# Routed expert tiles: down products three tiles behind, both pairs of transposes adjacent, other buffer counts

**Trace summary.** The page is one execution under the profiler, slowest core; times in us unless marked ns, Lnnn a source line. Parts: engine busy times, 40 slices in busy tenths (PEclk is TensorE's granted clock), DMA queues, the critical chain, the costliest instruction groups (busy, mean ns, idle before and its releaser), DMA issues. The chain is left out here.

```text
span 1215.2 us, 17746 instructions
## 1 busy us (share of the span) xinstructions
PE 1143.1 (94%) x5842; PEld 950.5 (78%) x5842; DVE 700.6 (58%) x1547; ACT 441.7 (36%) x874; POOL 435.3 (36%) x436
## 2 busy tenths in 40 slices
PE   5999999999999998389999879999999999999997
PEld 4877778787878786289998757878788888888876
DVE  4336353635363635566675656767676768675753
ACT  3332232232323231144453435344434344453421
POOL 0222232313131322086775434344434344432232
PEclk9999999999999999589999989999999999999999
DMA  5010101010110000165555321121212121201010
GB/s 214 1 32 23 46 9 48 5 48 10 43 31 22 14 23 5 37 188 149 153 164 144 96 72 48 35 70 35 71 35 69 35 69 31 74 18 35 1 35 18
DMA packets 52493, 68.56 MB, mean 56 GB/s; under 512 B 5840, under 2 KB 44496, under 8 KB 52432
## 3 DMA queue, kind: packets, MB, share of 16 engines
q1 hardware_dynamic: 45904, 49.94, 13.0%
q0 software_dynamic: 6528, 17.83, 5.6%
HBM read 45.74 MB, written 22.02 MB: 56 GB/s over the span
## 5 line engine op out<-in xcount | busy, mean ns | idle before, releaser
L825 POOL TENSOR_TENSOR p_hl<-p_s,p_hh 128x512 fp32r<-128x512 f32 x64 | 84.1, 1315 | 352.0 <-ACT p_hh L584 352.0
L675 DVE TENSOR_TENSOR p_s<-p_s,p_pair 128x512 f32<-128x512 f32 x64 | 44.0, 687 | 150.8 <-ACT p_s L579 149.7
L1953 POOL TENSOR_TENSOR p_cl<-p_s,p_ch 128x512 fp32r<-128x512 f32 (+1 forms) x48 | 67.9, 1416 | 159.7 <-ACT p_ch L1728 159.7
L579 ACT ACTIVATE p_s<-p_pair 128x512 f32<-128x512 f32 x64 | 38.3, 599 | 233.7 <-PE p_pair L107 233.7
L1826 DVE TENSOR_TENSOR p_s<-p_s,p_pair 128x512 f32<-128x512 f32 (+1 forms) x96 | 65.3, 685 | 87.1 <-ACT p_s L1723 84.0
L1953 POOL TENSOR_TENSOR p_ml<-p_mx,p_mh 128x512 fp32r<-128x512 f32 (+1 forms) x48 | 66.1, 1380 | 101.1 <-ACT p_mh L1733 101.0
L105 PE MATMUL p_pair<-w_xl,w_wh 128*128 128x512 f32 x256 | 102.2, 399 | 0.0
L106 PE MATMUL p_pair<-w_xh,w_wl 128*128 128x512 f32 x256 | 101.3, 396 | 0.0
L107 PE MATMUL p_pair<-w_xh,w_wh 128*128 128x512 f32 x256 | 101.1, 395 | 0.0
L1403 POOL DMA_INDIRECT p_xg<-h,w_tile_tokens x72 | 71.5, 993 | 76.6 <-POOLq L376 36.3
L1723 ACT ACTIVATE p_s<-p_pair 128x512 f32<-128x512 f32 (+1 forms) x96 | 57.2, 596 | 99.6 <-PE p_pair L107 98.0
(11 more groups left out here) (350 smaller groups left out, 3284.2 us busy)
## 6 DMA issues: line engine op xcount, KB each, us to landing
y<-p_yb SPq DMA_DIRECT2D x72, 128.0 KB, 2.2
p_stage<-w SPq DMA_DIRECT2D x36, 121.5 KB, 2.8
w_xraw<-xT SPq DMA_DIRECT2D x8, 512.0 KB, 3.8
h<-p_rows SPq DMA_DIRECT2D x8, 512.0 KB, 3.2
w_h_xc<-x SPq DMA_DIRECT2D x8, 512.0 KB, 4.7
x<-w_h_xc SPq DMA_DIRECT2D x8, 512.0 KB, 3.0
p_yo<-x SPq DMA_DIRECT2D x8, 512.0 KB, 3.9
out<-p_yo SPq DMA_DIRECT2D x8, 512.0 KB, 2.9
```

What stands on the lines that cost most here:

```text
L579: nc.scalar.activation(s[:, c % 2, :], pair[c % 2][0][:, :], ACT.Silu).then_inc(s_done, 1)
L675: nc.vector.tensor_tensor(s[:, c % 2, :], s[:, c % 2, :], pair[c % 2][1][:, :], ALU.mult).then_inc(h_done, 1)
L825: nc.gpsimd.tensor_tensor(hl[:, c % RING, :], s[:, c % 2, :], hh[:, c % RING, :], ALU.subtract).then_inc(h_lo, 1)
L1953: nc.gpsimd.tensor_tensor(out, a, b, ALU.subtract).then_inc(sem, 1)
```

**Timings so far.**

| what | us |
|---|---|
| median of three executions (1214.58 to 1216.29) | 1216.19 |
| the profiled execution / its span | 1217.12 / 1215.2 |
| TensorE matmuls busy in the span | 1143.1 (94%) |
| VectorE busy in the span | 700.6 (58%) |
| first and last start of a transpose into `ph` (72 tiles) | 525.2 and 692.3 |
| TensorE busy, 545 to 600 us (granted clock 1.00) | 53.98 of 55.00 |
| TensorE busy, 650 to 698 us (granted clock 1.00) | 42.41 of 48.00 |
| two successive starts of the `ph` transposes, steady stretch | 582.40 and 584.53 |
| one tile's down matmuls start / the `ph` transposes behind them | 581.59 / 582.40 |
| TensorE waits at the barrier to phase_3 | 5.1 |

**Computes.**

```python
probs = softmax(h @ Wr)                      # 8 experts
topk_w, topk_idx = top_k(probs, 2)           # weights renormalised
for e in range(8):
    g, u = h @ Wg[e], h @ Wu[e]              # 256 -> 176
    y[e] = (silu(g) * u) @ Wd[e]             # 176 -> 256
out = sum_e combine[e] * y[e]
x = x + out
```

**Change tried.** Before, TensorE's order in iteration n is gate and up of tile n, transposes of gathered rows n+2, down of tile n-2, transposes of gated rows n-1. The change makes it gate and up of n, down of n-3, transposes of gated rows n-1, transposes of gathered rows n+2. The split gated rows get three buffers, the gathered rows five in place of six. ScalarE and VectorE take the gated rows' split ahead of the gathered rows' split, and VectorE copies the down product out ahead of both. `start` and `place` get no memory of their own but lie in buffers that are free at that time.

```diff
-RX, RY, RH = 6, 3, 2
+RX, RY, RH, RD = 5, 3, 2, 3
...
-        hh, hl = m.sb("hh", [P, RH, 2 * P], F32R), m.sb("hl", [P, RH, 2 * P], F32R)
+        hh, hl = m.sb("hh", [P, RD, 2 * P], F32R), m.sb("hl", [P, RD, 2 * P], F32R)
...
-        start = m.sb("start", [P, npairs])
+        start = head.vt[:, :, :].rearrange("p b s -> p (b s)")[:, 0:npairs]
...
-                for n in range(NT + 2):
-                    if n >= 2:
-                        store(n - 2)
+                for n in range(NT + 3):
+                    if n >= 3:
+                        store(n - 3)
...
                 def turn_hidden(n):
                     pe.wait_ge(hu_done, n + 1)
+                    reach(pe, h_lo, n)
...
                 def down(n, weights):
                     pe.wait_ge(h_lo, n + 1)
-                    out, s = py[:, 0:D], n % RH
+                    reach(pe, y_taken, n)
+                    out, s = py[:, 0:D], n % RD
...
-                for n in range(NT + 2):
+                for n in range(NT + 3):
                     if n < NT:
...
                         gate_up(n, chosen[n][0])
-                    if n + 2 < NT:
-                        turn_x(n + 2)
-                    if n >= 2:
-                        if n == 2:
+                    if n >= 3:
+                        if n == 3:
                             pe.wait_ge(down_lo, 2)
-                        down(n - 2, chosen[n - 2][1])
+                        down(n - 3, chosen[n - 3][1])
                     if 1 <= n <= NT:
                         if n == 1:
                             pe.wait_ge(hid_zero, 1)
                         turn_hidden(n - 1)
+                    if n + 2 < NT:
+                        turn_x(n + 2)
...
# ScalarE
                         silu(n)
+                    if 1 <= n <= NT:
+                        split_hidden(n - 1)
                     if n + 2 < NT:
                         split_x(n + 2)
-                    if 1 <= n <= NT:
-                        split_hidden(n - 1)
...
# VectorE
                         hidden(n)
+                    if n >= 3:
+                        take_y(n - 3)
+                    if 1 <= n <= NT:
+                        split_hidden(n - 1)
                     if n + 2 < NT:
                         split_x(n + 2)
-                    if n >= 2:
-                        take_y(n - 2)
-                    if 1 <= n <= NT:
-                        split_hidden(n - 1)
...
                     if n == 20:
                         dve.wait_ge(piece_lo, HEAD_PIECES)
+                        dve.wait_ge(placed, 6)
                         head.prepare(V)
...
-               "place": m.sb("place", [P, NG * SUB * 2], U32),
...
+        big["place"] = big["expert"][:, :, :].rearrange("p s k -> p (s k)").bitcast(U32)
```

More of the change, by code:

```diff
@@ L1251, in split_hidden @@
                     act.wait_ge(h_turned, n + 1)
-                    reach(act, y_done, n - RH + 1)
-                    nc.scalar.copy(hh[:, n % RH, :], ph[:, 0:2 * P]).then_inc(h_hi, 1)
+                    reach(act, y_done, n - RD + 1)
+                    nc.scalar.copy(hh[:, n % RD, :], ph[:, 0:2 * P]).then_inc(h_hi, 1)
                 act.wait_ge(hid_zero, 1)
@@ L1310, in split_hidden @@
                     dve.wait_ge(h_hi, n + 1)
-                    V.tensor_tensor(hl[:, n % RH, :], ph[:, 0:2 * P], hh[:, n % RH, :], ALU.subtract).then_inc(h_lo, 1)
+                    V.tensor_tensor(hl[:, n % RD, :], ph[:, 0:2 * P], hh[:, n % RD, :], ALU.subtract).then_inc(h_lo, 1)
                 def take_y(n):
@@ L1334, in place @@
                     if part == 3:
-                        V.reduce_sum(start[:, :], own[:, :, :], X).then_inc(placed, 1)
+                        V.reduce_sum(start, own[:, :, :], X).then_inc(placed, 1)
                     if part == 4:
-                        V.tensor_scalar(start[:, :], start[:, :], float(P), None, ALU.mult).then_inc(placed, 1)
+                        V.tensor_scalar(start, start, float(P), None, ALU.mult).then_inc(placed, 1)
                     if part == 5:
-                        V.tensor_tensor(big["place"][:, :], start[:, :], lane, ALU.add).then_inc(placed, 1)
+                        V.tensor_tensor(big["place"], start, lane, ALU.add).then_inc(placed, 1)
                 V.memset(hid[:, :, IM:2 * P], 0.0).then_inc(hid_zero, 1)
```

**After the run.** The edit hardly moved the run time (-0.3%).

| | before | changed |
|---|---|---|
| median, us | 1215.03 (7 executions) | 1211.51 (7 executions) |
| lowest to highest, us | 1213.95 to 1216.36 | 1209.97 to 1212.69 |
| span of the profiled execution, us | 1215.2 | 1209.2 |

The ratio is 0.997, with a 95% interval of 0.9959 to 0.9981: the change makes the kernel 3.5 us faster. The executions of each kernel fall into two groups by their mean granted clock of TensorE, 0.976 to 0.977 and 0.979 to 0.982, the second 1 to 3 us shorter, and of the two that were profiled the one before is of the first group (0.977) and the changed one of the second (0.980).

What follows compares the result with a forecast made beforehand. TensorE, busy 53.98 of 55.00 us in phase_2's steady stretch, was taken to set the pace. The terms 5.9 + 1.5 - 1.0 - 0.4 = 6.0 us saved led to a forecast of 1210.0 us, range 1205.5 to 1214.5.

Steps and rivals of the forecast that it cites:

- The surcharge of transposes: phase_2, TensorE: a matmul behind a transpose pair costs 82 ns extra; making both pairs adjacent saves 72 x 0.082 = 5.9 us.
- The lag of three: phase_2: down matmuls get a whole tile more for the gated rows' split; 1.5 us of TensorE's 3.0 us waits saved.
- One more copy at the end: End of phase_2: one more copy stands there, costing 0.4 us.
- Less slack for the gathered rows: phase_2: gathered rows transposed 0.8 us later, split last; slack falls 2.0 to 0.7 us, long VectorE insertions may cost 1 us.
- The way to a slower kernel: phase_2, VectorE: copy and splits overrun 0.7 us slack in most tiles; 11 us lost, near 1221 us; chance of slower 0.07.
- The later stages only start earlier: Stages after phase_2: they start earlier by the sum of the terms, 6.0 us.

**Why the prediction came near, and which steps of it failed.**

The forecast of 1210.0 us, range 1205.5 to 1214.5, is 1.5 us from the measured 1211.5 us, but in good part by luck. It summed up a gain of 6.0 us from a median before of 1216.2 us (three executions); over seven executions that median is 1215.0 us, and the gain is 3.5 us. The largest term, 5.9 us, was not there. Without it the sum comes to 0.1 us, a time outside the range; about half of the gap is filled by a cost that the prediction did not have.

- **The surcharge of transposes, 5.9 us: wrong.** I took that a matmul behind a pair of transposes costs 82 ns extra, since it lasts 0.36 us where others last 0.28 us, and that putting both pairs together removes one such surcharge for each tile. The duration did fall, from 366 to 285 ns, but the step from tile to tile only from 2.13 to 2.11 us; the 57 steps that are away from the reads and from the stage's first and last tiles became 0.62 us shorter in all. The extra duration was the transposes' own time: a pair now takes 0.22 us from its start to the next pair's, and had taken 0.13 us in front of a matmul. Busy time of overlapping matmuls is not cost; the distance of starts is. With the new order and the old lag of two tiles, the plain steps were 2.11 to 2.14 us.
- **What the prediction did not have: the read of expert numbers, 1.8 us of the gain and the main single cause.** Ahead of each eighth tile TensorE reads a word into a register. The read stands behind its last wait, for VectorE's split of the gated rows. In the kernel before it starts 0.07 us after that split at tiles 8 to 48 and takes 0.31 to 0.75 us there, and 0.8 us follow until the gate product; the matmuls queued behind the wait cover 1.02 us. The change puts the transposes of gathered rows between, so that 1.22 us are covered (the split ends at 582.68 + 0.42 = 583.10, the next gate product starts at 584.33). The reads are shorter too (median 0.43 us instead of 0.70 us), but that gained nothing at these tiles: they start later after the split, and from the split to the gate product it is 1.43 us on average before and 1.42 us after. The eight steps shrank from 22.61 to 20.82 us. Reading all words ahead of the tiles in the kernel before, with the order of work untouched, brought 1211.5 us, as much as the whole change; reading each one an iteration early brought 1212.2 us; reading each twice cost 6 us.
- **The lag of three, 1.5 us saved in waits: the mechanism holds, the worth doesn't.** The waits for the split are gone. The split did not get a whole tile more, though: it ends at 583.10 and must be done before the next transposes of gated rows, at 583.97, overwrite what it reads, so its slack rose from 0.08 to 0.87 us. With the lag, buffers and waits alone the kernel took 1215.4 us, a ratio of 1.0 (0.999 to 1.001). It shortened the steps into the 63 tiles that follow no read by 1.4 us, but longer steps at the reads (0.5 us) and at the stage's end (0.7 us) took that back. On top of the new order it is worth more: from the first SiLU to phase_3 the changed kernel takes 174.29 us, with the old lag 175.07 us. So about 0.8 us of the change need both parts, by the traces; the times, 1211.5 and 1212.9 us, go the same way, with overlapping spreads (the means of executions with a like mean granted clock are 0.8 us apart at 0.976 to 0.977, 1.0 us at 0.979 to 0.982).
- **One more copy at the end, 0.4 us: held in size.** It is one more down product with its copy, which the first tiles no longer hold. From the last SiLU to phase_3 it is 11.96 us before and 12.31 us after.
- **Less slack for the gathered rows, from 2.0 to 0.7 us: held, and the 1 us set aside for long insertions on VectorE was too much.** In a plain tile (no read, no special step) the split of gathered rows ends at 583.44 and the matmuls that need it start at 584.33, a slack of 0.9 us. Only the step into tile 51 was long (2.84 us instead of 2.13 us), and the next was short (1.23 us instead of 2.03 us).
- **The way to a slower kernel, VectorE's chain of copy and splits overrunning in most tiles: did not come.** Plain steps got shorter.
- **The later stages only start earlier: held.** Phase_3 takes 514.05 us before and 514.01 us after.

The main cause of the 3.5 us, then: nearly half (1.8 us of the 3.8 us by which the traces differ in phase_2) is a register read that the new order of TensorE exposes less. The rest lies in four places: 1.3 us in the first tiles (0.8 us of them a down product that moved to the stage's end, 0.2 us the clock of the profiled execution and not the change), 0.6 us in 57 other tiles together, 0.6 us in the last two, less 0.4 us at the stage's end. For these the traces show where, not why. That the reads cost something, and that they cost less after the change, is shown by taking them out of both kernels: 3.0 and 1.3 us by the traces, and the times bear it out within their spread. That queued work covers more of the read is read from the starts, 1.22 us against 1.02 us; the kernel with the new order and the old lag has the 1.22 us and the whole saving, the one with the lag alone has 1.02 us and none of it. Open is why a read takes 0.31 us at one place and 0.86 us at another, and why it starts later after the split in the changed kernel.

**What to carry to other kernels.**

Price a change in TensorE's order of work by the distance of starts over a whole period, never by the durations of the instructions next to the seam. When one step in eight is longer, ask first what the code does there that the others don't: a value read into an engine's register belongs ahead of the loop, or at least ahead of that engine's last wait before its use. Where the profile says "issue" for an idle time, the releaser named in a neighbouring row can be innocent: the 0.57 us that a weight load was shown to wait for VectorE vanished when the reads moved.

**What the runs showed of the hardware.**

A read of one word from SBUF into a register of TensorE took 0.29 to 0.86 us in these traces. In the kernel before it cost up to 0.6 us of matmul time at each eighth tile, although the plain tiles around it ran without a gap. Between the end of the read and the first product whose address comes from it lay 0.8 us. A second read right behind the first took about 0.30 us and started some 0.35 us after the first one's end, and it cost 0.6 to 0.7 us. Placed 2.5 us ahead of that product, the read cost nothing and took 0.31 us in the median. A transpose of 128x128 fp32 elements takes about 0.11 us of TensorE: four of them and a gate matmul fill the 0.61 us from 581.86 to 582.47, and a gate matmul alone steps by 0.16 us. A down matmul, which has twice the columns of a transpose, steps by 0.12 us, hardly more.

The granted clock stood at 0.50 (1.2 GHz) across the change from phase_1 to phase_2, for 41 us in the profile before and 34 us in the changed one, with the same code up to there; ahead of phase_2 these two executions lie 2.1 us apart. A gain of 3.5 us is read safely only from many executions.
